# A decoder layer's step list: order, PSUM banks and eviction engines written out one by one

## The edit

The rings that dealt out banks in turn, and the steps in blocks, give way to a list in which every step has its own place and bank. The scores of a quad need not start together in the list, and `pt` may use all banks. Of the 24 evictions of turned probabilities VectorE had the 8 of slot 0 and ScalarE the 16 of slot 1; now a set names 12 for VectorE. Rounding of matrix 1 (`tern` 1) moves ahead of the last `o`; the `aT` transposes and both `xm` move behind the last scores; every `down` part waits for its own turned columns. The loads behind the last `k` and `q` wait for all of `v`, `k` and `q`, whose order is now free.

```diff
+DVE_TURNS = {(0, 0, 0), (0, 0, 1), (0, 1, 0), (0, 1, 1), (0, 1, 2), (1, 0, 0), (1, 0, 1), (1, 1, 0), (1, 1, 1), (1, 1, 2), (2, 0, 0), (2, 1, 1)}
...
+    def at(bank, *name, parts=1):
+
+        return item(*name, bank=bank, parts=parts)
...
-            do(*[it[c:c + 1] for it in v])
...
+            if c < KD - 1:
+                do(*[it[c:c + 1] for it in v])
...
+    do(v[0][3:4], v[1][3:4], at(W0, "q", 2), ("q_out", 2), v[3][3:4], at(O0, "xproj", 0), at(O1, "xproj", 1))
+    do(("abs", 0, 0), at(W1, "ms", 0, 1, 1), at(M1, "ms", 0, 1, 3), at(M0, "ms", 0, 1, 2), at(W0, "ms", 0, 1, 0))
+    do(at(S1, "k", 1), at(O1, "energy", 0), ("sums_inv", 0, 1), at(W1, "q", 3), at(M1, "q", 1), ("q_out", 3))
+    do(("k_out", 1), ("q_out", 1), v[2][3:4], at(O0, "energy", 1), at(S1, "energy", 2), at(M0, "ms", 0, 0, 2))
+    do(at(M1, "ms", 0, 0, 3), at(W1, "ms", 0, 0, 1), at(W0, "ms", 0, 0, 0), at(O1, "energy", 3), at(S1, "pt", 0, 1, 0))
+    do(at(O0, "pt", 0, 0, 1), at(M0, "pt", 0, 1, 1), at(S0, "pt", 0, 1, 3), at(S1, "pt", 0, 1, 2), ("abs", 0, 1))
+    do(at(O0, "pt", 0, 0, 0), at(M0, "ms", 1, 1, 2), at(M1, "ms", 1, 1, 3), at(W1, "ms", 1, 1, 1), ("sums_inv", 0, 0))
+    do(at(W0, "ms", 1, 1, 0), at(S1, "od", 0, 1), ("e_norm", 2), ("o", 0, 1), at(O1, "od", 0, 0), ("o", 0, 0))
...
+    do(at(S1, "od", 2, 1), at(S0, "total", 1), at(M0, "ms", 3, 1, 2), at(M1, "ms", 3, 1, 3), ("scale", 1))
+    do(at(O0, "wo", 0, parts=4)[3:4], ("o", 2, 1), at(W0, "wo", 1, parts=4)[0:1], at(O1, "pt", 3, 1, 0), ("add", 0))
+    do(at(W0, "wo", 1, parts=4)[1:2], at(M0, "pt", 3, 1, 2), ("tern", 1, 0), at(S1, "pt", 3, 1, 3))
+    do(at(M1, "pt", 3, 1, 1), ("sums_inv", 3, 1), at(S0, "aT", 1), at(M0, "aT", 0), ("tern", 1, 1), at(S1, "aT", 2))
+    do(at(O1, "aT", 3), ("tern", 1, 2), at(M1, "od", 3, 1), ("o", 3, 1), ("tern", 1, 3), at(W1, "x1T", 0))
+    do(at(W0, "wo", 1, parts=4)[2:4], at(O1, "xm", 0), ("add", 1), at(M1, "x1T", 1), at(W1, "xm", 1), ("xadd", 0))
+    do(("x_quant", 0), ("abs", 2, 0), ("abs", 2, 1), at(O1, "x2qT", 0), at(O0, "factor", 0), ("abs", 2, 2))
+    do(at(W0, "up", 0, 0), at(S1, "up", 0, 1), ("x_factors", 0), ("silu_table",), ("silu", 0, 0), at(S0, "gate", 0, 0))
+    do(at(O0, "gate", 0, 1), ("xadd", 1), at(O1, "gate", 0, 2), at(S0, "up", 0, 2), at(M1, "gate", 0, 3))
...
+    do(("silu", 1, 3), ("tern", 2, 0), ("tern", 2, 1), ("inner", 1, 3), ("tern", 2, 2), at(W1, "t2", 0, 0))
+    do(at(O0, "t2", 0, 1), at(M0, "h1", 1, 1), at(S1, "up", 1, 3), at(M1, "h2", 0, 0), at(S0, "t2", 0, 2))
+    do(at(O0, "h2", 0, 1), at(O1, "t2", 0, 3), at(M0, "h2", 0, 2), at(W1, "h1", 1, 2), at(O1, "h1", 1, 3))
+    do(("tern", 2, 3), at(S0, "h2", 0, 3), at(W0, "t2", 1, 0), ("y_max", 0, 0), ("y_max", 0, 1), at(O0, "t2", 1, 1))
...
-                if kind == "pt" and name[2] == 1:
...
+                if kind == "pt" and name[1:] not in DVE_TURNS:
...
-                    if half == 0:
-                        wait_emptied(pe, *[("yT", s, n) for n in range(part * NS // parts, (part + 1) * NS // parts)])
+                    wait_emptied(pe, *[("yT", s, n) for n in range(part * NS // parts, (part + 1) * NS // parts)])
...
```

More of the change, by code:

```diff
@@ L207, in layer_steps @@
-    do(("inner", 0, 1), ("x_quant", 1), ("scaled", 0, 2), ("silu", 0, 2), g[0, 3], item("x2qT", 1, ring=s_ring), h1(0, 1), ("inner", 0, 2), up[0, 3], ("scaled", 0, 3), ("silu", 0, 3), ("x_factors", 1))
-    do(h1(0, 2), g[1, 0], item("factor", 1, ring=s_ring), ("inner", 0, 3), ("scaled", 1, 0), ("silu", 1, 0), up[1, 0], h1(0, 3), item("total", 2, ring=s_ring), ("scale", 2), g[1, 1], ("inner", 1, 0), ("scaled", 1, 1), ("silu", 1, 1))
-    do(up[1, 1], t2(0, 0), h1(1, 0), ("inner", 1, 1), ("tern", 2, 0), g[1, 2], ("scaled", 1, 2), ("silu", 1, 2), h2(0, 0), up[1, 2], t2(0, 1), h1(1, 1), ("inner", 1, 2), ("tern", 2, 1), ("y_max", 0, 0))
@@ L210, in layer_steps @@
[L210 to L213, removed]
@@ L214, in layer_steps @@
-    do(*down[0], ("y_quant", 1), yT(1, 0), yT(1, 1), yT(1, 2), down[1][0][:1], yT(1, 3), down[1][0][1:])
-    do(("out", 0, 0), ("out", 0, 1), ("out", 1, 0), ("out_norm", 0), down[1][1], ("out", 1, 1), ("out_norm", 1))
+            if c < KD - 1:
+                do(*[it[c:c + 1] for it in v])
+    do(v[0][3:4], v[1][3:4], at(W0, "q", 2), ("q_out", 2), v[3][3:4], at(O0, "xproj", 0), at(O1, "xproj", 1))
+    do(("abs", 0, 0), at(W1, "ms", 0, 1, 1), at(M1, "ms", 0, 1, 3), at(M0, "ms", 0, 1, 2), at(W0, "ms", 0, 1, 0))
@@ new lines, in layer_steps @@
+    do(at(W0, "ms", 1, 1, 0), at(S1, "od", 0, 1), ("e_norm", 2), ("o", 0, 1), at(O1, "od", 0, 0), ("o", 0, 0))
+    do(at(S0, "pt", 1, 1, 2), ("abs", 0, 2), at(M0, "ms", 1, 0, 2), at(W0, "ms", 1, 0, 0), at(W1, "ms", 1, 0, 1))
+    do(at(M1, "ms", 1, 0, 3), ("e_norm", 3), ("e_norm", 0), at(O0, "k", 3), at(S1, "pt", 1, 1, 1), ("k_out", 3))
+    do(("sums_inv", 1, 0), ("sums_inv", 1, 1), at(O1, "pt", 1, 1, 0), ("abs", 0, 3), ("e_norm", 1), at(W0, "k", 2))
+    do(("k_out", 2), at(M1, "pt", 1, 1, 3), ("abs", 1, 0), at(O0, "total", 0), ("scale", 0), at(S0, "pt", 1, 0, 0))
@@ new lines, in layer_steps @@
+    do(at(M0, "ms", 2, 0, 2), at(W0, "ms", 2, 0, 0), at(W1, "ms", 2, 0, 1), at(M1, "ms", 2, 0, 3), ("tern", 0, 0))
+    do(at(O0, "pt", 1, 0, 1), ("abs", 1, 1), at(S1, "od", 1, 1), at(W1, "ms", 2, 1, 1), at(M1, "ms", 2, 1, 3))
+    do(at(W0, "ms", 2, 1, 0), ("o", 1, 1), at(M0, "ms", 2, 1, 2), ("sums_inv", 2, 0), at(O0, "pt", 2, 0, 1))
+    do(at(S0, "od", 1, 0), at(W1, "pt", 2, 1, 1), ("sums_inv", 2, 1), at(O1, "pt", 2, 0, 0), ("o", 1, 0))
+    do(at(S1, "pt", 2, 1, 0), at(M0, "ms", 3, 0, 2), at(M1, "ms", 3, 0, 3), at(W1, "ms", 3, 0, 1))
@@ new lines, in layer_steps @@
+    do(at(W0, "ms", 3, 0, 0), at(O0, "wo", 0, parts=4)[0:1], at(O1, "od", 2, 0), at(M1, "pt", 3, 0, 1), ("tern", 0, 1))
+    do(("sums_inv", 3, 0), at(S0, "pt", 2, 1, 3), at(W1, "pt", 3, 0, 0), ("o", 2, 0), at(O0, "wo", 0, parts=4)[1:2])
+    do(at(S1, "pt", 2, 1, 2), ("tern", 0, 2), at(O0, "wo", 0, parts=4)[2:3], ("abs", 1, 2), ("tern", 0, 3))
+    do(at(O1, "od", 3, 0), ("o", 3, 0), ("abs", 1, 3), at(W0, "ms", 3, 1, 0), at(W1, "ms", 3, 1, 1))
+    do(at(S1, "od", 2, 1), at(S0, "total", 1), at(M0, "ms", 3, 1, 2), at(M1, "ms", 3, 1, 3), ("scale", 1))
@@ new lines, in layer_steps @@
+    do(("x_quant", 0), ("abs", 2, 0), ("abs", 2, 1), at(O1, "x2qT", 0), at(O0, "factor", 0), ("abs", 2, 2))
+    do(at(W0, "up", 0, 0), at(S1, "up", 0, 1), ("x_factors", 0), ("silu_table",), ("silu", 0, 0), at(S0, "gate", 0, 0))
+    do(at(O0, "gate", 0, 1), ("xadd", 1), at(O1, "gate", 0, 2), at(S0, "up", 0, 2), at(M1, "gate", 0, 3))
+    do(("silu", 0, 1), ("scaled", 0, 0), ("abs", 2, 3), ("scaled", 0, 1), ("x_quant", 1), at(O0, "up", 0, 3))
+    do(at(W1, "x2qT", 1), ("inner", 0, 0), ("inner", 0, 1), ("scaled", 0, 2), ("silu", 0, 2), at(W0, "h1", 0, 0))
@@ new lines, in layer_steps @@
+    do(at(M0, "h1", 0, 1), at(S1, "factor", 1), at(O1, "gate", 1, 0), at(W1, "up", 1, 0), ("x_factors", 1))
+    do(at(M1, "total", 2), ("scaled", 0, 3), ("silu", 0, 3), ("silu", 1, 0), ("silu", 1, 1), ("inner", 0, 2))
+    do(("scaled", 1, 0), ("scale", 2), ("inner", 0, 3), ("scaled", 1, 1), at(W0, "gate", 1, 1), at(S0, "gate", 1, 2))
+    do(("inner", 1, 0), at(M0, "gate", 1, 3), ("scaled", 1, 2), at(O1, "up", 1, 1), at(O0, "up", 1, 2), ("silu", 1, 2))
+    do(at(S1, "h1", 0, 2), at(W1, "h1", 0, 3), ("inner", 1, 1), ("scaled", 1, 3), at(M1, "h1", 1, 0), ("inner", 1, 2))
@@ new lines, in layer_steps @@
+    do(("silu", 1, 3), ("tern", 2, 0), ("tern", 2, 1), ("inner", 1, 3), ("tern", 2, 2), at(W1, "t2", 0, 0))
+    do(at(O0, "t2", 0, 1), at(M0, "h1", 1, 1), at(S1, "up", 1, 3), at(M1, "h2", 0, 0), at(S0, "t2", 0, 2))
+    do(at(O0, "h2", 0, 1), at(O1, "t2", 0, 3), at(M0, "h2", 0, 2), at(W1, "h1", 1, 2), at(O1, "h1", 1, 3))
+    do(("tern", 2, 3), at(S0, "h2", 0, 3), at(W0, "t2", 1, 0), ("y_max", 0, 0), ("y_max", 0, 1), at(O0, "t2", 1, 1))
+    do(("y_max", 0, 2), ("y_max", 0, 3), ("y_quant", 0), at(S0, "h2", 1, 0), ("y_max", 1, 0), at(O0, "h2", 1, 1))
@@ new lines, in layer_steps @@
+    do(at(W0, "t2", 1, 2), ("y_max", 1, 1), ("y_max", 1, 2), at(W1, "yT", 0, 0), at(M0, "t2", 1, 3), ("y_max", 1, 3))
+    do(("y_quant", 1), at(W0, "h2", 1, 2), ("out", 0, 0), at(O1, "yT", 0, 1), at(S0, "h2", 1, 3), at(W1, "yT", 0, 2))
+    do(at(S1, "yT", 0, 3), at(W0, "down", 0, 0, parts=4)[0:3], at(S1, "down", 0, 1))
+    do(at(W0, "down", 0, 0, parts=4)[3:4], at(W1, "yT", 1, 0), at(O0, "yT", 1, 1), ("out", 0, 1), at(M0, "yT", 1, 2))
+    do(at(O1, "yT", 1, 3), ("out", 1, 0), at(W1, "down", 1, 0, parts=4), ("out_norm", 0), ("out", 1, 1))
@@ L216, in layer_steps @@
+    do(at(O0, "down", 1, 1), ("out_norm", 1))
     return work
@@ L356, in wait_ternary, with probs_columns @@
         eng.wait_ge(ternary_ready, max(terns.after((k, q)) for q in which))
+    def probs_columns(s, n):
+        return probsT[1][:, n, :] if s else probsT[0][:, 2 * n:2 * n + 2, :].rearrange("p j t -> p (j t)")
     def unit(s, n):
@@ L391, in _ @@
```

(18 more changed lines are left out.)

## The program it belongs to

```python
def reference(x, ctx, ...):                                   # x (4, 512, 512)
    x = layernorm(x + attn(x, w_qkv, w_o))                    # causal, 16 heads of 32
    x = layernorm(x + xattn(x, ctx, Wq, bq, Wk, bk))          # x @ softmax(q k^T)^T, q and k both from ctx
    x = layernorm(x + ffn(x, w_gate, w_up, w_down))
    return x
# ffn: weights ternary (round(w / mean|w|), clipped to -1..1), activations in 8 bits by row;
#      down(quant(fwht(silu(gate) * up))), fwht over 2048
```

## Where the time went without the edit

| what | before |
|---|---|
| median of 3 runs | 187.83 us (186.92 to 187.85) |
| profiled execution | 186.6 us, its span 184.8 us |
| spans of the 8 cores | 181.1 to 184.8 us |
| TensorE matmul busy | 145.2 us (79%) |
| VectorE busy | 112.3 us (61%) |
| ScalarE busy | 101.4 us (55%) |

### One profiled run, no edit

The page is one execution under the profiler, slowest core; times in us unless marked ns, Lnnn a source line. Parts: engine busy times, 40 slices in busy tenths (PEclk is TensorE's granted clock), DMA queues, the critical chain, the costliest instruction groups (busy, mean ns, idle before and its releaser), DMA issues.

```text
span 184.8 us, 3325 instructions; the slowest of 8 cores (181.1 to 184.8 us)
## 1 busy us (share of the span) xinstructions
PE 145.2 (79%) x1254; PEld 116.0 (63%) x1254; DVE 112.3 (61%) x234; ACT 101.4 (55%) x201; POOL 7.6 (4%) x17
## 2 busy tenths in 40 slices
PE   7958999698796765599592697394998999969980
PEld 7746887485584654376271536144598999859770
DVE  1345451626943464796519008998397678997982
ACT  4265562474857594577739434263666346745330
POOL 0024100000000000000000002000010000000011
PEclk9999999799699997869969569969999999996999
DMA  5899899997006300000000750001900000000003
GB/s 135 244 327 331 302 340 351 348 344 291 18 0 244 130 0 0 4 0 0 0 4 0 215 241 4 0 0 35 411 12 0 4 4 0 0 0 4 0 0 113
DMA packets 5054, 20.58 MB, mean 111 GB/s; under 512 B 816, under 2 KB 1072, under 8 KB 3376
## 3 DMA queue, kind: packets, MB, share of 16 engines
q1 hardware_dynamic: 5040, 20.38, 32.6%
HBM read 19.86 MB, written 0.52 MB: 110 GB/s over the span
## 4 chain that ended last, share of the span: by engine, by line
PE 49%; DVE 23%; ACT 12%; issue 6%; DMA 5%; SPq 2%; POOLq 0%; POOL 0%; ACTq 0%; DVEq 0%
PE bank L910 6%; DMA w_raw<-w_qk 5%; PE bank L891 5%; PE bank L776 4%; PE bank L777 4%; PE bank L778 4%; DVE rounded L657 4%; PE bank L865 4%; PE bank L942 4%; ACT exps L485 3%; PE bank L842 3%; ACT absolute L461 3%; PE bank L855 3%; PE bank L927 3%; PE bank L917 3%
## 5 line engine op out<-in xcount | busy, mean ns | idle before, releaser
L485 ACT ACTIVATE exps<-bank,neg_max 128x256 f32<-128x256 f32 (+1 forms) x32 | 18.1, 580 | 11.3 <-DVE neg_max L616 8.8
L616 DVE TENSOR_REDUCE neg_max<-bank 128x1 f32<-128x256 f32 (+1 forms) x32 | 15.6, 550 | 11.7 <-PE bank L845 11.7
L865 PE MATMUL bank<-probsT,v_sb 128*32 128x128 f32 x192 | 8.6, 323 | 13.9 <-ACT probsT L502 9.3
L855 PE MATMUL bank<-ident,exps 128*128 128x128 f32 x96 | 14.4, 296 | 4.0 <-ACT e_sb L476 2.0
L865 PEld LDWEIGHTS bank<-probsT,v_sb 128*32 128x32 f32 x192 | 6.0, 126 | 16.1 <-issue 13.7
L855 PEld LDWEIGHTS bank<-ident,exps 128*128 128x128 f32 x96 | 11.5, 150 | 6.0 <-ACT probsT L502 2.5
L776 PE MATMUL bank<-xT_lo,wqkv_hi 128*128 128x512 f32 (+1 forms) x32 | 11.9, 370 | 1.2 <-DVE wqkv_lo L559 1.2
L502 ACT COPY probsT<-bank 128x512 f32<-128x512 f32 x16 | 8.8, 602 | 5.1 <-PE bank L855 5.1
L777 PE MATMUL bank<-xT_hi,wqkv_lo 128*128 128x512 f32 (+1 forms) x32 | 11.4, 356 | 0.0
L778 PE MATMUL bank<-xT_hi,wqkv_hi 128*128 128x512 f32 (+1 forms) x32 | 11.2, 351 | 0.0
L559 DVE TENSOR_TENSOR wqkv_lo<-w_raw,wqkv_hi 128x1024 fp32r<-128x1024 f32 (+1 forms) x5 | 5.6, 1120 | 7.9 <-ACT wqkv_hi L445 7.8
(11 more groups left out here) (152 smaller groups left out, 338.2 us busy)
## 6 DMA issues: line engine op xcount, KB each, us to landing
gate_raw<-gate SPq DMA_DIRECT2D x4, 1024.0 KB, 18.0
up_raw<-up SPq DMA_DIRECT2D x4, 1024.0 KB, 19.7
down_raw<-down SPq DMA_DIRECT2D x4, 1024.0 KB, 7.6
w_raw<-w_qk SPq DMA_DIRECT2D x4, 512.0 KB, 9.4
x_raw<-x_T SPq DMA_DIRECT2D x4, 256.0 KB, 8.6
w_raw<-w_v SPq DMA_DIRECT2D x4, 256.0 KB, 8.8
wo_raw<-w_o SPq DMA_DIRECT2D x1, 1024.0 KB, 6.3
ctx_raw<-ctx_T SPq DMA_DIRECT2D x1, 512.0 KB, 10.5
```

Of the source, the lines that this page charges most:

```text
L485: act.activation(exps[s][:, j, :], src[:, 0:Q if s == 0 else T], ACT.Exp, bias=neg_max[:, g, s, j:j + 1], accum_out=sums_of[:, g, s, j:j + ...
L616: dve.tensor_reduce(neg_max[:, g, s, j:j + 1], src[:, 0:Q if s == 0 else T], AX_X, ALU.max, negate=True).then_inc(max_ready, 1)
L855: ins = pe.transpose(out[:, at:at + P], exps[s][:, j, pos * P:(pos + 1) * P], ident[:])
L865: pe.matmul(out[DH * j:DH * (j + 1), 0:P], v_sb[:, pos, head * DH:(head + 1) * DH], probsT[s][:, j, pos * P:(pos + 1) * P], start=pos == 0 ...
```

## Measured

Faster: a run takes 20.2% less time than it did.

| what | before | after |
|---|---|---|
| median | 187.54 us | 149.52 us |
| ratio of the times, 95% interval | | 0.798 (0.795 to 0.801) |
| span of the profiled execution | 184.8 us | 147.7 us |
| TensorE matmul busy, 1,254 matmuls in both | 145.2 us (79%) | 131.6 us (89%) |
| VectorE busy | 112.3 us (61%) | 113.8 us (77%) |

The span is 37.1 us shorter. TensorE's idle time in it fell by 23.5 us (39.6 to 16.1), and the busy time of the same matmuls by 13.6 us.

What follows compares the result with a forecast made beforehand. The prediction saw engines waiting in turn in attention, VectorE bounding 112 to 128 us, and TensorE full from 128 to 160 us. It summed 187.8 - 4 - 7 to near 177 us, range 169.5 to 184.5.

Steps and rivals of the forecast that it cites:

- The third of TensorE's idle time in attention, 7 us: Attention, 32 to 112 us: freer banks, independent steps and evictions split 12 to 12 give back 7 of 20.4 us idle.
- Nothing from the order where TensorE is full: From 128 to 160 us, TensorE busy 31.29 of 32 us: the order can give nothing there.
- Nothing from 160 us on: From 160 us on: VectorE holds the same reductions and quantisations in nearly the same order, so 0 gain.
- 4 us from the rounding of the up weights: From 112 to 128 us: moving this rounding ahead of the last group's output returns 4 of 6.6 us TensorE idle.
- The stall around the cross products: Behind the last scores: both cross products have little to fill their waits; fine order may stall attention as it fills.
- The rival of 190 us: Waits around both cross products plus attention stalls make about 190 us; slower by over 0.5% had chance 0.07.

## Review

### Why the prediction was wrong

The direction was right, and so was the place: a list that three engines walk in order makes them wait for each other. The prediction expected 177 us. The kernel takes 149.5 us.

**The main cause.** The steps up to the residual after the cross attention carry most of it: with the new list for them alone, and the earlier feed-forward behind it, the kernel took 158.1 us, 28.4 us less than the earlier kernel measured beside it (186.5), of a gain of 38.0. More than half of that is the order by itself: with the earlier two-bank rings from the first transpose on and the earlier deal of evictions put back too, the time was 170.6 us, 16.6 less than before (187.1). The rest, some 12 us, comes only when banks and evictions are added to the order. In the whole new list, the earlier rings cost 11.8 us (161.3), and the earlier deal of evictions 3.5 us (153.0). The last 8.6 us are the order and banks of the steps behind that residual.

**What in the order acts.** Before, slot 1 of three groups of heads stood in a row, and in two of these groups ScalarE's part of the list put the last two evictions of turned probabilities behind the exps of the next group and a weight sum of 1.9 us. TensorE waited up to 5.4 us for such an eviction: its transposes were done at 98.07 us, and ScalarE came to evict them at 102.35. With nothing but the two slots alternating, and the steps around them shifted with the blocks so that the four evictions of each of these two groups stand together, the earlier kernel took 176.3 us, 10.8 us less, and the waits of the V products for evictions fell from 11.8 to 2.3 us. Which of the two it was, the alternation or the sums and exps moved away, is not shown.

The Trainium skill's page "Perfetto Trace Analysis" says in its section "Optimization Strategy" that a kernel whose most contended engine changes over time may gain from interleaving those regimes. Here VectorE was busy for 15.06 of the 16 us from 112 to 128 us, just before the feed-forward, and the rounding that filled it now stands beside attention work. The trace agrees in that TensorE's idle time from the first scores to the first feed-forward matmul fell from 25.1 to 6.5 us, though no run made that move alone.

**The third of TensorE's idle time in attention, 7 us.** This step failed, being far too small. From the first scores to 15.8 us before the first feed-forward matmul, TensorE's idle time fell from 18.44 to 4.98 us: 13.5 us, nearly three quarters of it. The third was a guess about how much independent work the list had. The profile had a number to start from: from 32 to 112 us VectorE was busy for 42.73 of 80 us and ScalarE for 49.98, so the 20.4 us in which TensorE idled were what another order could be asked for. The free banks were named in the prediction but not priced. With one bank at hand a chain of transposes and evictions can go round in lockstep, one engine at a time: in the run with the old rings, four transposes of the cross attention shared one bank, and a round of 0.67 us on TensorE and 0.59 us on ScalarE took 1.33 us. The same section of the Trainium skill says that the same gap repeating on an engine can mean that there is not enough PSUM for the next tile; the gaps of 0.7 us between those rounds agree.

**The clock was left out of the sum.** The profile showed a granted clock of 0.85 in the attention stretch, and the prediction took the busy 59.62 us as fixed work. The same 1,254 matmuls took 13.6 us less after the change. The clock has two levels, 1.2 and 2.4 GHz (the same matmul of 512 columns took 0.43 us in some places of the earlier kernel and 0.23 in others); before, after 4 us in which TensorE was busy for 0.07 us, the next 4 us were granted 0.57, and the first cross product ran 5.44 us. With 132 extra matmuls filling waits of the earlier kernel, that product ran 3.65 us and the kernel took 182.6 us, ratio 0.973. So a clock of 0.94 in place of 0.85 in the attention was by itself worth about 5 us; how much of the 13.6 us of busy time shortened the kernel beyond that, no run separates. The Trainium skill's page "TensorE: Matmul & The Clock Gate", Part 1, says that the clock follows how busy TensorE has recently been. These traces agree.

**Nothing from the order where TensorE is full.** This step failed too. From the first feed-forward matmul to the last product of gate and up, TensorE was busy for 98% of the time before and 100% after, yet the stretch fell from 29.4 to 22.1 us. Work was moved out of it: 361 matmuls lie in it before and 326 after. The 8 of the second cross product now stand in the attention, and more of the two transforms and of the transposes between them in the last part, where TensorE had 8.0 us idle before and 5.8 after. With the earlier order of these steps behind the new attention, ScalarE sat idle 4.2 us and then did 3.8 us of weight sums ahead of the first SiLU, and TensorE waited 3.1 us.

**The start was not in the sum.** The first scores come 4.7 us earlier, with k and q of group 1, which had held two of the scores' banks, now behind them.

**Nothing from 160 us on.** Right in the number: from the last product of gate and up to the end it is 27.6 us before and 27.0 after. The reason given, that VectorE holds the same work there, is not the whole: VectorE is busy for 21.6 and 22.1 us of it, and TensorE's share rose from 19.6 to 21.2.

**4 us from the rounding of the up weights.** Not measured by itself. The wait was read a little wrong: in TensorE's list the first feed-forward matmul stood behind the transposes of slot 1's residual, and these waited 2.6 us for VectorE, which came to that residual at 126.34 us, right behind the last quarter of the rounding. In the 15.8 us before the first feed-forward matmul TensorE's idle time fell from 6.6 to 1.5 us, 5.1 us, but other work now stands there too. The new feed-forward order with that rounding and the second cross product moved ahead, behind the earlier order of the attention and with the new deal of evictions, gave 5 us in all (ratio 0.973).

**The stall around the cross products.** The rival of 190 us did not come: TensorE waited 0.7 us within the two products, and their 16 matmuls were busy for 7.3 us, against 9.1 before. The first of them had stood behind the last scores in the earlier kernel already.

**Left open.** How much of the order's 16.6 us is the earlier start was not tried. The price of the rings is that of this order with rings; part of it comes from four transposes sharing one bank, and another order might need fewer banks.

### What to carry to other kernels

When no engine is full in a stretch and each walks a fixed list, take the idle time of the fullest engine as the amount to price an order from, not a guessed share of it, and ask which buffers and banks each reordering needs: here the order gave 16.6 us, and banks and the deal of evictions some 12 more. Look in each engine's list for long independent steps that stand ahead of an eviction for which TensorE waits. A stretch where one engine is full can still shrink, if work can leave it for a stretch where that engine waits. Read busy time together with the granted clock: at 0.85, some of the busy time is itself a result of the waits.

### What was not expected of the hardware

Adding work made the kernel faster: 132 matmuls of 256 columns in TensorE's waits raised the granted clock between 34 and 126 us from 0.85 to 0.94 and took the time from 187.1 to 182.6 us. And with TensorE busy in matmuls for 88% to 89% of the span on all eight cores, the granted clock of the slowest core stayed at 1.00 for 91 us on end, from 29.4 to 120.7 us.
